# Attention turns of a four-layer transformer kernel: maxima products side by side, transposes last in a turn, the first maxima spread anew

## The chip, the cores and the metric

One Trainium2 chip, all 8 cores, one program on each. Every core works alone: cores 0 to 3 take the first batch item, 4 to 7 the second, each with another order of tokens and heads, and each writes a quarter of the last layer's rows. There is no exchange between cores. The metric is the device time of the slowest core in microseconds (us), the median of several runs.

## The reference

Four transformer blocks over x of shape 2 x 1024 x 288 in fp32, 16 heads of 18, hidden width 1152:

```python
ada = silu(c) @ W_ada + b_ada                 # six vectors: shift, scale, gate, twice
h = modulate(layernorm(x), shift_msa, scale_msa)
qkv = h @ W_qkv + b_qkv
attn = softmax(q * scale @ k^T)               # per head, 1024 x 1024
x = x + gate_msa * (attn @ v @ W_proj + b_proj)
h = modulate(layernorm(x), shift_mlp, scale_mlp)
x = x + gate_mlp * (gelu(h @ W_fc1 + b_fc1) @ W_fc2 + b_fc2)
```

In layers 0, 1 and 3 each of the two sequences attends over its 1024 tokens. (Layer 2, CROSS in the code, splits them over groups and has a code path of its own, which the change leaves alone.) The last layer computes a quarter of the queries on each core.

## The kernel before

Each layer goes through queries and keys, attention, projection and the two products of the MLP. The attention of layers 0 and 1 is cut into nine **passes**, the last layer's into four, and a pass into eight **turns**, one for each block of 128 keys (`kc`). The first two passes of layers 0 and 1 have half the units, so their 16 turns are half-turns; turns 16 to 71 are full ones. A full turn is, on TensorE:

- four score products (L1648, `ps<-q_stack,k_stack`, 118 rows by 512 columns, bf16), written to three PSUM banks in rotation and exponentiated by ScalarE (L989);
- the *auxiliary* items, which go in a ring over two pairs of PSUM banks (3 and 4, 5 and 6). Item n waits until item n-2 was read (`aux_free`);
- `weigh_values`, the product of the previous turn's exponentials with V (L1662, four output tiles of 32 rows side by side, fp32).

The exponentials need the row maxima of the scores ahead of time, so an auxiliary item of kind **max** computes raw scores for a later pass (L1617, `ps<-k_stack,q_stack`, two 54-row products on two row groups of the array at once) and VectorE reduces the 1024 columns of a bank pair (L1251, `maxima<-ps`). In `("max", p, i)` p is the pass and i the unit. After the last one of a pass VectorE forms `neg_max` (L1254), an item **split** transposes it (L1624), VectorE makes two bf16 parts of it (L1261, L1263), and SyncE sends them by DMA (L646, `q_stack<-neg_parts`) into rows of the stacked queries. The first scores of that pass wait for these rows (L1642, `neg_rows_loaded`). An item **output** transposes the finished heads of a stage (L1628) for VectorE to divide (L1269 to L1281).

The stacked keys and queries of the later heads come by SyncE's DMA (L602) behind the first split; the first max item of a pass waits for its group of heads (`stack_loaded`).

`aux_plan` (L188) writes the order out: `first` ahead of turn 0, then a list of items for each turn. The function `_` of TensorE emits a turn; before the change it puts the first half of the list between the score pairs and the rest after them, then the weighing. Half-turns with more than one item run each max product twice (`times`), and a split there has eight empty products of `keep_awake` (L1378) ahead of it. Below T0, T1 and so on are turns, M2.0 is `("max", 2, 0)`.

Of the kernel before, what the change touches and what calls it, by code (L numbers as in the profile page):

```python
# [42 lines left out]
TT = T // P  # L43
# [141 lines left out]
    return 16 * n  # L185


def aux_plan(l):  # L188

    if l == CROSS:  # L190
        return [], [], []
    stream = [[("max", p, i) for i in range(n)] for p, n in enumerate(MAX_UNITS[l])]

    spare = 4 if l == LAST else 2
    first = stream[0] + [("split", 0)] + stream[1][:spare]
    left, turns, due = sum(stream[1:], [])[spare:], [], None
    for p, (stage, _, _, _) in enumerate(PASSES[l]):
        for kc in range(TT):
            items = []
            if due is not None:  # L200
                items.append(("split", due))
                due = None
            n = MAX_UNITS[l][min(p + 1, len(stream) - 1)] // TT if kc < TT - spare else MAX_UNITS[l][-1] // TT
            for item in left[:n]:
                items.append(item)
                if item[2] == MAX_UNITS[l][item[1]] - 1:
                    due = item[1]
            del left[:n]
            if kc == 2 and p > 0 and stage != PASSES[l][p - 1][0]:
                items.append(("output", PASSES[l][p - 1][0]))  # L210
            turns.append(items)
    assert not left and due is None
    return first, turns, [("output", STAGES[l] - 1)]
# [71 lines left out]
def build_program(nc, x_in, cond, ada_w, ada_b, ln_rows, w_qkv, w_qkv_x, w_proj, w_proj_x, w_proj_c,  # L285
# [113 lines left out]
    with ExitStack() as ctx:  # L399
# [948 lines left out]
        def _(pe):  # L1348
# [26 lines left out]
            def keep_awake(bank, n):  # L1375

                for _ in range(n):
                    nc.tensor.matmul(ps[:, bank, 0:P], ident[:], ident[:], start=True, stop=True)  # L1378
# [17 lines left out]
            for l in range(L):  # L1396
# [196 lines left out]
                if l != CROSS:  # L1593
# [3 lines left out]
                    def auxiliary(item, times=1):  # L1597
                        n = count[0]
                        count[0] += 1
                        bank = 3 + 2 * (n % 2)  # L1600
                        if n < 2:

                            pe.wait_ge(rest_done, before("parts", l) + NM - 1 + n)
                        else:
                            pe.wait_ge(aux_free, aux + n - 1)
                        if item[0] == "max":


                            _, p, i = item
                            s, _, t0, t1 = PASSES[l][p]  # L1610
                            pair, t, half = i // (2 * (t1 - t0)), t0 + i // 2 % (t1 - t0), i % 2
                            h0 = s * STAGE_HEADS[l] + 2 * pair
                            if i == 0:
                                group = group_of(l, h0)
                                pe.wait_ge(stack_loaded[group], loads(l, group))
                            for j, r in list(enumerate((slice(0, TERMS), slice(LOW, SROWS)))) * times:
                                ins = nc.tensor.matmul(ps[:, bank + j], q_of(l, r, h0 + j, slice(t * P, (t + 1) * P)),  # L1617
                                                       k_stack[r, h0 + j, half * HALF:(half + 1) * HALF], start=True, stop=True)
                        elif item[0] == "split":
                            m = MAX_UNITS[l][item[1]]  # L1620
                            if times > 1:
                                keep_awake(bank + 1, 8)
                            pe.wait_ge(neg_max_ready, before("pass", l) + item[1] + 1)
                            ins = nc.tensor.transpose(ps[0:m, bank, 0:P], neg_max[:, item[1] % 2, 0:m], ident[:])  # L1624
                        else:
                            pe.wait_ge(o_copied, outputs + item[1] + 1)
                            for t in range(tiles):
                                ins = nc.tensor.transpose(ps[:, bank, t * P:(t + 1) * P], o_T[:, item[1] % 2, t * P:(t + 1) * P], ident[:])  # L1628
                        ins.then_inc(aux_ready, 1)
# [49 lines left out]
                    keep_awake(2, 10)  # L1679
                    for turn, items in enumerate(turns):  # L1680
                        n = PASS_UNITS[l][turn // TT]
                        mid = (len(items) + 1) // 2


                        times = 2 if n < GH // UNIT_PARTS[l] and len(items) > 1 else 1
                        for k in range(n):
                            scores(turn, k)
                            if k == n // 2 - 1:
                                for item in items[:mid]:
                                    auxiliary(item, times)  # L1690
                        for item in items[mid:]:
                            auxiliary(item, times)
                        if turn > 0:
                            weigh_values(turn - 1)
                    weigh_values(len(turns) - 1)
                    for item in after:
                        auxiliary(item)
# [144 lines left out]
```

## Time and profile before

| | us |
|---|---|
| median of 3 runs (1107.09 to 1109.64) | 1107.48 |
| profiled execution, own time | 1104.92 |
| its span, core 6 of 8 (others 1090.2 to 1102.6) | 1103.1 |
| TensorE busy | 959.7 (87%) |
| VectorE busy | 667.0 (60%) |
| ScalarE busy | 510.5 (46%) |
| chain of work that ended last: TensorE, VectorE, DMA | 69%, 14%, 9% of the span |
| attention, turns 0 to 71, of layer 0 | 90.3 to about 294 |
| the same of layer 1 | 435.7 to about 639 |
| attention of the last layer, 32 turns | 1019.3 to about 1066 |

In the timeline a row is a run of equal instructions on one engine: start, the time from the first start to the last end, and their number. The start-to-start distance of two rows is what a step costs its engine. "[0.57 <-DVE maxima L1251]" behind a row is idle time ahead of it and what ended it.

### The profile page before, as it was taken

The page shows a single profiled execution, that of the slowest core. Times are in us where ns is not written, and L with a number is a line of the kernel's source. Part 1 is how long each engine was busy: PE and PEld are TensorE (multiplying, and loading weights), DVE is VectorE, ACT ScalarE, POOL GpSimd, SP SyncE. Part 2 cuts the span into 40 slices and gives each one's busy share as a digit, 9 for nine tenths or more (in the row PEclk, how much of TensorE's full clock was granted, in tenths as well). Part 3 has the DMA queues.
Part 4 walks back from the last instruction along what each step waited for, and adds up shares of the span by engine and source line. Part 5 has one row for each costly group of instructions (what it writes and reads, how often), then busy time and mean ns, then how long its engine had stood idle before and what let it go on. Part 6 is the DMA issues. An engine that isn't in the chain of part 4 may idle for free.

```text
span 1103.1 us, 15467 instructions; the slowest of 8 cores (1090.2 to 1103.1 us)
## 1 busy us (share of the span) xinstructions
PE 959.7 (87%) x6210; PEld 556.4 (50%) x6210; DVE 667.0 (60%) x1090; ACT 510.5 (46%) x906; POOL 207.8 (19%) x211
## 2 busy tenths in 40 slices
PE   1768999999879997999999989995689989984987
PEld 1553222222368874222222267884578778872346
DVE  4556888887293766788888365561512373755823
ACT  1423476777722542457777844511122233440763
POOL 2006710000020002660000000003592000003740
PEclk9978999999999998999999999997555699995998
DMA  7264510000230046621000054019420400035400
GB/s 159 62 201 137 148 66 1 1 1 1 55 117 1 1 81 193 178 93 34 1 2 1 1 135 55 1 36 185 91 77 1 118 34 1 1 94 168 129 17 11
DMA packets 33883, 74.20 MB, mean 67 GB/s; under 512 B 5587, under 2 KB 9887, under 8 KB 33812
## 3 DMA queue, kind: packets, MB, share of 16 engines
q1 hardware_dynamic: 28020, 56.01, 18.9%
q0 software_dynamic: 5792, 17.21, 6.9%
q8 instruction: 49, 0.80, 0.3%
q14 instruction: 22, 0.18, 0.1%
HBM read 56.74 MB, written 16.31 MB: 66 GB/s over the span
## 4 chain that ended last, share of the span: by engine, by line
PE 69%; DVE 14%; DMA 9%; SPq 3%; ACT 3%; issue 2%; POOL 1%; DVEq 0%; POOLq 0%; ACTq 0%
PE ps L1405 13%; PE ps L1662 12%; PE ps L1648 12%; PE ps L1617 8%; DVE maxima L1251 5%; PE ps L1530 3%; PE ps L1758 3%; PE ps L1760 3%; PE ps L1759 3%; DMA k_stack<-parts_scratch 2%; PE ps L1391 2%; PE ps L1378 2%; DMA parts_scratch<-parts 2%; PE ps L1544 1%; DMA c_v<-heads_scratch 1%
## 5 line engine op out<-in xcount | busy, mean ns | idle before, releaser
L1251 DVE TENSOR_REDUCE maxima<-ps 128x2 f32<-128x1024 f32 x288 | 340.3, 1221 | 89.2 <-PE ps L1617 89.0
L989 ACT ACTIVATE prob<-ps 128x512 f32<-128x512 f32 x576 | 308.5, 601 | 153.4 <-PE ps L1648 151.8
L1662 PE MATMUL ps<-prob,V 128*32 128x512 f32 (+1 forms) x1280 | 173.5, 562 | 0.7 <-ACT prob L989 0.4
L1648 PE MATMUL ps<-q_stack,k_stack 118*128 118x512 bf16 x512 | 162.5, 386 | 6.5 <-ACT prob L989 4.5
L1648 PEld LDWEIGHTS ps<-q_stack,k_stack 118*128 118x128 bf16 x512 | 38.5, 97 | 179.3 <-ACT prob L989 127.3
L1617 PE MATMUL ps<-k_stack,q_stack 54*128 54x512 bf16 x592 | 107.9, 390 | 12.0 <-DMA k_stack<-parts_scratch 8.1
L1008 ACT ACTIVATE hid<-ps 128x512 f32<-128x512 f32 (+1 forms) x63 | 35.7, 567 | 88.9 <-PE ps L1405 77.1
L1758 PE MATMUL ps<-w_hi,hid_hi 128*128 128x288 f32 x234 | 71.3, 305 | 0.0
L1760 PE MATMUL ps<-w_lo,hid_hi 128*128 128x288 f32 x234 | 69.0, 295 | 0.0
L1759 PE MATMUL ps<-w_hi,hid_lo 128*128 128x288 f32 x234 | 69.0, 295 | 0.0
L1617 PEld LDWEIGHTS ps<-k_stack,q_stack 54*128 54x128 bf16 x592 | 24.5, 93 | 86.0 <-issue 59.4
L1314 DVE TENSOR_TENSOR hid_lo<-hid,hid_hi 128x512 fp32r<-128x512 f32 (+1 forms) x63 | 40.8, 652 | 35.0 <-ACT hid_hi L1013 34.9
L1405 PE MATMUL ps<-hT_hi,w_hi 128*128 128x512 f32 (+1 forms) x126 | 50.4, 400 | 13.0 <-ACT hid L1008 7.8
L1205 DVE TENSOR_TENSOR x<-x,ps 128x288 f32<-128x288 f32 x50 | 22.0, 452 | 54.9 <-PE ps L1761 47.2
L1391 PE MATMUL ps<-ident,H 128*128 128x128 f32 (+1 forms) x228 | 34.2, 310 | 23.9 <-DVE H L1113 23.9
L880 ACT CAST hT_hi<-ps 128x512 fp32r<-128x512 f32 (+1 forms) x40 | 21.0, 566 | 72.5 <-PE ps L1391 72.4
L1662 PEld LDWEIGHTS ps<-prob,V 128*32 128x32 f32 x1280 | 27.3, 108 | 45.3 <-issue 25.4
L1405 PE MATMUL ps<-hT_lo,w_hi 128*128 128x512 f32 (+1 forms) x126 | 48.9, 388 | 0.0
L707 POOL TENSOR_SCALAR mods<-mods 128x576 f32<-128x576 f32 x2 | 3.3, 1658 | 241.4 <-DMA mods<-mods_scratch 241.4
L1405 PE MATMUL ps<-hT_hi,w_lo 128*128 128x512 f32 (+1 forms) x126 | 48.8, 387 | 0.0
L780 POOL DMA_DIRECT2D raw<-w_proj x3 | 2.6, 859 | 237.7 <-DMA parts_scratch<-parts 237.7
L685 POOL TENSOR_TENSOR w_lo<-raw,w_hi 128x768 fp32r<-128x768 f32 (+1 forms) x24 | 45.9, 1912 | 2.0
(177 smaller groups left out, 1645.8 us busy)
## 6 DMA issues: line engine op xcount, KB each, us to landing
k_stack<-parts_scratch SPq DMA_DIRECT2D x48, 216.0 KB
q_stack<-parts_scratch SPq DMA_DIRECT2D x32, 216.0 KB
ada_tile<-ada_w SPq DMA_DIRECT2D x3, 1944.0 KB
raw<-w_fc POOLq DMA_DIRECT2D x12, 432.0 KB, 4.1
parts_scratch<-parts SPq DMA_DIRECT2D x16, 288.0 KB
raw<-w_fc POOLq DMA_DIRECT2D x12, 384.0 KB, 5.3
raw<-w_qkv SPq DMA_DIRECT2D x8, 432.0 KB, 12.5
heads_scratch<-stage SPq DMA_DIRECT2D x6, 504.0 KB
```

Of the source, the lines that this page charges most:

```text
L685: nc.gpsimd.tensor_tensor(lo, src, hi.bitcast(F32), ALU.subtract).then_inc(pool_chain, 1)
L989: nc.scalar.activation(prob[:, turn % 2, k], ps[:, u % 3], ACT.Exp, scale=ATTN_SCALE).then_inc(exp_done, 1)
L1251: nc.vector.reduce_max(dst, ps[:, bank:bank + 2], AX_X).then_inc(aux_free, 1)
L1314: nc.vector.tensor_tensor(hid_lo[:, i % FC, 0:width], hid[:, i % 2, 0:width], hid_hi[:, i % FC, 0:width].bitcast(F32), ALU.subtract).then_ ...
L1391: ins = nc.tensor.transpose(dst, src, ident[:])
L1405: ins = nc.tensor.matmul(dst, s, m, start=(n == 0), stop=(n == len(stationary) - 1))
L1617: ins = nc.tensor.matmul(ps[:, bank + j], q_of(l, r, h0 + j, slice(t * P, (t + 1) * P)), k_stack[r, h0 + j, half * HALF:(half + 1) * HALF] ...
L1648: ins = nc.tensor.matmul(ps[:, u % 3, j * width:(j + 1) * width], k_stack[0:SROWS, head, kc * P:(kc + 1) * P], q_of(l, slice(0, SROWS), he ...
L1662: ins = nc.tensor.matmul(ps[TILE_HEADS * j:TILE_HEADS * (j + 1), 7, 0:width], V[:, kc, head * VW:head * VW + TILE_HEADS], prob[:, turn % 2 ...
L1758: nc.tensor.matmul(bank, hid_hi[:, c, cols], w2_hi[:, c], start=(c == 0), stop=False)
L1759: nc.tensor.matmul(bank, hid_lo[:, c, cols], w2_hi[:, c], start=False, stop=False)
L1760: nc.tensor.matmul(bank, hid_hi[:, c, cols], w2_lo[:, c], start=False, stop=False)
```

## The change

It has four parts. In a turn all max items now stand together between the score pairs (in the middle of the turn), and the others (split, output) behind the weighing. In `aux_plan` the items of the first pass are spread by a table: one in T0, T1, T3 and T4, two in T2, and two in each turn from T5 on, so that from M2.0 on each stands one turn earlier than before. A split stands behind the max items of its turn. The empty products ahead of a split in half-turns are gone.

```diff
+FIRST_SINGLE = (0, 1, 3, 4)
+    full = MAX_UNITS[l][-1] // TT
...
-            items = []
-            if due is not None:
-                items.append(("split", due))
-                due = None
-            n = MAX_UNITS[l][min(p + 1, len(stream) - 1)] // TT if kc < TT - spare else MAX_UNITS[l][-1] // TT
-            for item in left[:n]:
-                items.append(item)
+            n = 1 if p == 0 and kc in FIRST_SINGLE else full
+            items, split = left[:n], due
+            due = None
+            for item in items:
                 if item[2] == MAX_UNITS[l][item[1]] - 1:
                     due = item[1]
             del left[:n]
+            if split is not None:
+                items.append(("split", split))
...
-                            if times > 1:
-                                keep_awake(bank + 1, 8)
...
-                        mid = (len(items) + 1) // 2
+                        row_groups = [item for item in items if item[0] == "max"]
                         for k in range(n):
                             scores(turn, k)
                             if k == n // 2 - 1:
-                                for item in items[:mid]:
+                                for item in row_groups:
                                     auxiliary(item, times)
-                        for item in items[mid:]:
-                            auxiliary(item, times)
                         if turn > 0:
                             weigh_values(turn - 1)
+                        for item in items[len(row_groups):]:
+                            auxiliary(item, times)
```

In the listings below L1617, L1624, L1628, L1648 and L1662 of before are L1620, L1625, L1629, L1649 and L1663 of the change.

TensorE, T5 and T6 of layer 0. Before:

```order
164 L1648 MATMUL ps<-q_stack,k_stack 128x512
165 L1378 MATMUL ps<-ident 128x128 x8
166 L1624 MATMUL ps<-ident,neg_max 8x128
167 L1617 MATMUL ps<-k_stack,q_stack 128x512 x4
168 L1648 MATMUL ps<-q_stack,k_stack 128x512
169 L1617 MATMUL ps<-k_stack,q_stack 128x512 x4
170 L1662 MATMUL ps<-prob,V 32x512 x2
```

That is T6, with split 1 and M2.0, M2.1 (each product twice). With the change the same items stand in T5:

```order
160 L1649 MATMUL ps<-q_stack,k_stack 128x512
161 L1620 MATMUL ps<-k_stack,q_stack 128x512 x8
162 L1649 MATMUL ps<-q_stack,k_stack 128x512
163 L1663 MATMUL ps<-prob,V 32x512 x2
164 L1625 MATMUL ps<-ident,neg_max 8x128
```

M2.0 and M2.1 have moved from T6 to T5 and ahead of split 1; the empty products are gone.

TensorE, T21 and T22 of layer 0, full turns. Before, T22 holds split 3:

```order
248 L1648 MATMUL ps<-q_stack,k_stack 128x512 x2
249 L1624 MATMUL ps<-ident,neg_max 16x128
250 L1617 MATMUL ps<-k_stack,q_stack 128x512 x2
251 L1648 MATMUL ps<-q_stack,k_stack 128x512 x2
252 L1617 MATMUL ps<-k_stack,q_stack 128x512 x2
253 L1662 MATMUL ps<-prob,V 32x512 x4
```

With the change it is in T21:

```order
227 L1649 MATMUL ps<-q_stack,k_stack 128x512 x2
228 L1620 MATMUL ps<-k_stack,q_stack 128x512 x4
229 L1649 MATMUL ps<-q_stack,k_stack 128x512 x2
230 L1663 MATMUL ps<-prob,V 32x512 x4
231 L1625 MATMUL ps<-ident,neg_max 16x128
```

The two pairs of max products have become one run of four, and the transpose stands last.

TensorE, T18 of layer 0, the turn with output 0. Before:

```order
228 L1648 MATMUL ps<-q_stack,k_stack 128x512 x2
229 L1617 MATMUL ps<-k_stack,q_stack 128x512 x4
230 L1648 MATMUL ps<-q_stack,k_stack 128x512 x2
231 L1628 MATMUL ps<-ident,o_T 128x128 x4
232 L1662 MATMUL ps<-prob,V 32x512 x4
```

With the change:

```order
214 L1649 MATMUL ps<-q_stack,k_stack 128x512 x2
215 L1620 MATMUL ps<-k_stack,q_stack 128x512 x4
216 L1649 MATMUL ps<-q_stack,k_stack 128x512 x2
217 L1663 MATMUL ps<-prob,V 32x512 x4
218 L1629 MATMUL ps<-ident,o_T 128x128 x4
```

Here the max products stood together before too; the output's transposes have moved behind the weighing.

## Rows read from the trace of the kernel before

**Rows 1.** Windows of core 6: window, its length, busy of each engine, PEclk, DMA

```profile
90.30:133.50 43.20, 41.60 (x220) 11.68 (x219) 31.62 (x32) 18.90 (x32) 31.02 (x30) 1.00 0.53 150
133.50:293.00 159.50, 151.46 (x882) 36.67 (x880) 117.96 (x132) 119.20 (x230) 7.45 (x8) 1.00 0.05 17
```

**Rows 2.** Timeline of TensorE, a plain full turn and the next one's start

```profile
202.70 0.61 PE L1648 MATMUL ps<-q_stack,k_stack 118*128 118x512 bf16 x2
203.24 0.39 PE L1617 MATMUL ps<-k_stack,q_stack 54*128 54x512 bf16 x2
203.56 1.07 PE L1662 MATMUL ps<-prob,V 128*32 128x512 f32 x8
204.56 0.60 PE L1648 MATMUL ps<-q_stack,k_stack 118*128 118x512 bf16 x2
```

**Rows 3.** Timeline of TensorE, the output turn T18 of layer 0

```profile
139.07 0.60 PE L1648 MATMUL ps<-q_stack,k_stack 118*128 118x512 bf16 x2
139.61 0.60 PE L1617 MATMUL ps<-k_stack,q_stack 54*128 54x512 bf16 x4
140.15 0.60 PE L1648 MATMUL ps<-q_stack,k_stack 118*128 118x512 bf16 x2
141.32 0.66 PE L1628 MATMUL ps<-ident,o_T 128*128 128x128 f32 x4 [0.57 <-DVE maxima L1251]
141.91 1.07 PE L1662 MATMUL ps<-prob,V 128*32 128x512 f32 x8
```

**Rows 4.** Timeline of VectorE in the same turn

```profile
140.04 2.36 DVE L1251 TENSOR_REDUCE maxima<-ps 128x2 f32<-128x1024 f32 x2 [0.54 <-PE ps L1617]
142.60 0.52 DVE L1281 TENSOR_TENSOR H<-ps,inv_den 128x144 f32<-128x144 f32 x2
```

**Rows 5.** Timeline of TensorE, then of VectorE: the split in a full turn

```profile
199.46 0.27 PE L1624 MATMUL ps<-ident,neg_max 128*16 128x128 f32 x1 [0.37 <-DVE neg_max L1254]
199.66 0.39 PE L1617 MATMUL ps<-k_stack,q_stack 54*128 54x512 bf16 x2
...
200.08 0.28 DVE L1263 TENSOR_TENSOR neg_parts<-ps,neg_parts 16x128 bf16<-16x128 f32 x1
```

**Rows 6.** Timeline of TensorE, T17: second score pair behind ScalarE's copy

```profile
137.04 0.78 PE L1648 MATMUL ps<-q_stack,k_stack 118*128 118x512 bf16 x2
```

**Rows 7.** Timeline of TensorE, turns with no max item, T67 and T68

```profile
282.00 0.82 PE L1648 MATMUL ps<-q_stack,k_stack 118*128 118x512 bf16 x3
...
284.40 0.82 PE L1648 MATMUL ps<-q_stack,k_stack 118*128 118x512 bf16 x3
```

**Rows 8.** Timeline of TensorE, layer 1: T5, the empty products and M2.0, T8

```profile
444.35 0.39 PE L1648 MATMUL ps<-q_stack,k_stack 118*128 118x512 bf16 x1
...
446.53 1.95 PE L1378 MATMUL ps<-ident 128*128 128x128 f32 x16
...
449.74 0.61 PE L1617 MATMUL ps<-k_stack,q_stack 54*128 54x512 bf16 x4 [1.15 <-DMA k_stack<-parts_scratch]
...
454.82 0.39 PE L1648 MATMUL ps<-q_stack,k_stack 118*128 118x512 bf16 x1
```

**Rows 9.** Timeline of SyncE's queue: issues of the second head group, layers 0 and 1

```profile
89.57 1.88 SPq L602 DMA_DIRECT2D k_stack<-parts_scratch  x4
...
436.17 2.54 SPq L602 DMA_DIRECT2D k_stack<-parts_scratch  x4
```

**Rows 10.** Timeline of VectorE, then TensorE, layer 0: split 1 and T8

```profile
103.33 0.28 DVE L1261 CAST neg_parts<-ps 8x128 bf16<-8x128 f32 x1 [2.09 <-PE ps L1624]
...
109.97 0.38 PE L1648 MATMUL ps<-q_stack,k_stack 118*128 118x512 bf16 x1 [1.60 <-DMA q_stack<-neg_parts]
```

**Rows 11.** Windows of core 6 ahead of attention, layer 0

```profile
76.90:83.70 6.80, 3.41 (x22) 1.79 (x20) 5.91 (x6) 1.00 (x3) 1.56 (x2) 1.00 0.66 202
83.70:90.50 6.80, 6.09 (x26) 4.66 (x26) 3.25 (x6) 0.00 (x0) 4.60 (x5) 0.50 0.23 82
```

**Rows 12.** Timeline of TensorE, the last layer's split in T4

```profile
1025.60 0.27 PE L1624 MATMUL ps<-ident,neg_max 128*8 128x128 f32 x1 [0.40 <-DVE neg_max L1254]
```

## The prediction

> **What bounds the kernel now.** I read the page first: TensorE is busy 87% of the span and holds 69% of the chain of work that ended last, so I went on with the windows of the attention stages and then with TensorE's timeline turn by turn. In the full turns of layer 0 it is busy 151.46 of 159.50 us at the full granted clock (1.00, the 2.4 GHz level), ScalarE 119.20 and VectorE 117.96 [rows 1]. So the order in which TensorE takes its work sets the turn, and the reader is to see in the timeline what each step costs it from start to start. In a plain turn a pair of scores takes 0.54, one max item 0.32, the weighing 1.00 [rows 2]: 2 x (0.54 + 0.32) + 1.00 = 2.72 us. Layer 1 repeats this 345 us later. The sum below is made against the profiled execution's own 1104.92 us, which lies 2.56 below the median of the runs shown, 1107.48; I put the difference on that median, since it is what will be measured.
>
> **1. Max items side by side.** The output turn already has them so: two items, four products, in 0.54 (139.61 to 140.15) [rows 3], against 2 x 0.32 apart [rows 2]. One change between the two ways of using the array is saved, 0.10 a turn; the plain turn becomes 3 x 0.54 + 1.00 = 2.62. T16 to T60 are 45 turns, 6 of them output turns that have it already: 39 x 0.10 = -3.9 a layer.
>
> **2. VectorE behind it.** Two reductions take 2.36 [rows 4], so 2.62 still leaves 0.26, but the ring is tight. In a turn that starts at 0 the first item starts at 0.54 and its reduction 0.43 later (139.61, 140.04), at 0.97; the second reduction starts at 2.15. A product that waits for a reduction starts 1.28 after the reduction's start (140.04, 141.32) [rows 3, 4]: the next turn's second item at 3.43, where it would like 2.62 + 0.76 = 3.38. It waits 0.05 in every second turn, three or four times in eight turns: 5.6 x 0.15 = +0.85 a layer.
>
> **3. Outputs behind the weighing.** Before, an output turn costs 0.54 x 3, the wait 0.57 and the rest up to 142.91: 3.84 [rows 3]. Now the wait is covered by the weighing: 2.62 + 0.59 for the transposes (141.32 to 141.91) = 3.21. What is late next is the ring: VectorE takes the output only when the second reduction is over, at 3.35, and needs about 0.8 (142.40 to 143.12 and the start [rows 4]), so the next turn's second item may start at about 4.2 and would like 3.97: +0.25. 3.46 against 3.84, six times: -2.3 a layer.
>
> **4. Splits behind the weighing.** Before, a split costs a wait of 0.37 and 0.20 for itself [rows 5], 0.64 over a plain turn with the displaced start. Now `neg_max` is long there, but the transpose (0.20) stands at 2.62, VectorE reads it at 3.35 and is done with both parts 0.65 later, and the next turn's items wait 0.07 and 0.35 for bank pairs: 0.67. So the wait only moves: 5 x 0.03 = +0.15 a layer. The DMA of its rows has time: the next pass starts some 5 us behind the cast, as before.
>
> **5. ScalarE's copy.** In the turn behind each stage's end the second score of the second pair starts late by 0.17 (0.78 in place of 0.61) [rows 6], since ScalarE copies the heads ahead of the exponentials. With the max items in one piece the second pair starts 0.22 later in the turn and the copy 0.10 earlier: 6 x 0.17 = -1.0 a layer.
>
> **6. The end of the list.** Pass 8's last max items leave T61 for T60, so one turn becomes a turn without them, 2.40 [rows 7], bound by ScalarE: -0.3. The output in T66 was hidden in ScalarE's wait and now stands at the end: +0.45. One split alone: no change.
>
> Items 1 to 6 are -3.9 + 0.85 - 2.3 + 0.15 - 1.0 + 0.15 = **-6.05 a layer, -12.1 for layers 0 and 1**.
>
> **7. The half-turns T8 to T15.** A max item, run twice, takes 0.54, so a half-turn is 2 x (0.32 + 0.54) + 1.00 = 2.70 and becomes 2.59 with four items' products in one run. Over eight: -0.85. The empty products ahead of split 2 go: those ahead of split 1 took 1.79 (from 446.53, the row's 1.95 less the overlap of its last product with the next [rows 8]): -1.8. Against that the ring: +0.25 in small waits and about +0.5 behind the split. -1.9 a layer, **-3.7** for two.
>
> **8. The half-turns T0 to T7: a new wait.** M2.0 is the first that needs the second group of heads, and it moves to T5. In layer 1 these loads land just at 449.74, where M2.0 waited for them 1.15 us already [rows 8], 11.0 after their last issue ended (436.17 + 2.54) [rows 9]. In the new order M2.0 is due 0.32 into T5, which starts at 444.35 + 0.65 (T2 has one more item, run twice): 445.3. It waits **4.4 us**, and behind it in TensorE's queue stand its half-turn's second score, the weighing and split 1, for which VectorE, SyncE's rows and T8 wait. After 449.74 the rest of the turn takes 0.97 + 0.32 + 0.98 = 2.27, so split 1 comes at 452.0. In 76.90 to 83.70 TensorE worked 3.41 of 6.80 us and was then granted 0.50 (1.2 GHz) for 6.80, in 108.3 to 110.0 it idled 1.60 and kept 1.00 [rows 11, 10, 1]; 4.4 is over both, so I count one stretch at the lower level, up to 1.3: split 1 at 453.3, against 448.3. Two more half-turns, with the split's own 0.20, give T8 at about 459.0, against 454.82: **+4.2**. The removed 1.79 and the old wait are in this difference. In layer 0 the loads were issued by 91.45 [rows 9] and land, by the same 11.0, at 102.5; M2.0 is due at 100.0 and waits 2.5. Split 1 comes at 104.8, with the lower clock 106.2, its cast 0.3 later, and the rows need 6.64 from cast to T8 (103.33, 109.97 [rows 10]): T8 between 111.7 and 113.2, I take 112.5 against 109.97, **+2.5**. Together **+6.7**.
>
> The Trainium skill (TensorE: Matmul & The Clock Gate, HAM oscillation) says that a wait for data of this kind brings the array back throttled, and that this can recur at each wait. By it the fall is sure in both layers, which is what the sum has; without a fall the sum would be 1 to 2 us lower.
>
> **9. The last layer.** One max item a turn, which stays where it is. Only splits and outputs move. Three splits lose a wait of 0.40 [rows 12], the outputs change by less than 0.1: **-1.1**.
>
> **Sum**: -12.1 - 3.7 + 6.7 - 1.1 = -10.2 us: 1094.7 on the profiled execution, **1097.3** on the median. Everything outside attention is hidden from the change: the next stage starts when the last output is divided, and POOL has nothing to do in the full turns (7.45 busy [rows 1]), so no weight becomes late.
>
> **Bounds.** Item 8 from +4 (loads land on time for layer 0, no clock fall) to +9 (rows late in both, two stretches lower). Items 2, 3 and 4 rest on waits of 0.05 to 0.35 that come out of differences: none at all gives 4 us less, all a tenth larger than computed gives 3 to 4 more. Item 5 may be nothing: +2. That is 1090 to 1103 for this case.
>
> **Rivals.** *VectorE takes over the turn.* If the bank pair written second comes free later than I count, TensorE waits each turn for what it saved; the turn stays at 2.72, items 1 and 5 give nothing: -10.2 + 7.8 + 2.0 = -0.4, about 1107. For it: the distance is 0.05 by item 2. Against it: a wait of 0.05 in one turn makes the turn longer and so removes the next one. The Trainium skill (TensorEngine Tiling (Array Packing), PSUM Bottleneck) warns of just this, that with row tiles the reading of PSUM becomes the limit; the rows have 2.36 against 2.62.
>
> *The clock stays down.* After the new wait in T5 TensorE remains at the lower level through the following half-turns, now without empty products. Each costs 2.6 more. Beyond the stretch counted, four such turns over both layers take the whole gain, and all eleven in each layer give +57, near 1150: slower. For it: the 6.80 us at 0.50 that followed a half idle stretch. Against it: T0 to T15 ran at 1.00 from end to end, the wait of 1.60 among them.
>
> *Less than said*: the ring's waits behind splits and outputs are twice mine and T8 later still, half the gain, 1102.
>
> **Chances.** Forecast 0.70, VectorE 0.13, half the gain 0.13, clock 0.04. A measurement of this kernel tells a change from none at about 0.3%, 3.3 us. Faster by more than that: forecast, half the gain: 0.82 (a little taken off at the edge); within: 0.14; slower: 0.04. The range, 1090 to 1106, takes in the forecast's bounds and half the gain, and nearly reaches the VectorE case.
>
> **What would show it.** TensorE's timeline: a plain turn of 2.62 to 2.67 with four max products in a row; output turn 3.2, the turn behind it near 2.9; the row of M2.0 in T5 of layer 1 with 4 us idle and the DMA of k_stack as its releaser, and 2.5 in layer 0; split 1 later than before by 2 to 5 us, the clock at 0.50 for one stretch there; T16 of layer 1 later than before, T16 of layer 0 about where it was, both attentions shorter by 4 to 6 us in all. A plain turn of 2.7 or more, VectorE without idle time, or several half-turns at 0.50 would prove it wrong; M2.0 without a wait would prove item 8 wrong.

## The result and the profile after

The change takes 1099.07 us (median of 4 runs, 1095.79 to 1100.44) against 1108.56 for the kernel before (4 runs, 1107.09 to 1115.22). The ratio is 0.9894 with a 95% interval of 0.9853 to 0.9936, so it is faster, by 7 to 16 us; the medians alone differ by 9.5 us (quotient 0.9914). Ratios here are taken over the executions without a die at a lower granted clock and medians over all, and the two can differ by some 0.3%. The profiled execution took 1095.79, its slowest core (2) spans 1094.0 against 1103.1.

The page of the changed kernel, its busy times and, out of the costliest groups, the max products:

```profile
PE 950.8 (87%) x6162; PEld 546.5 (50%) x6162; DVE 664.6 (61%) x1090; ACT 516.2 (47%) x906; POOL 208.4 (19%) x211
...
L1620 PE MATMUL ps<-k_stack,q_stack 54*128 54x512 bf16 x608 | 98.2, 394 | 19.9 <-DMA k_stack<-parts_scratch 11.8
```

The shares are what they were; the second row has the news: TensorE stood idle 11.8 us ahead of max products, for the loads of the stacked keys, where it was 8.1 before. TensorE's timeline, core 2, a turn with max items alone (T17, from 139.06), the output turn T18 (from 141.67), T19 and the start of T20:

```profile
139.06 0.60 PE L1649 MATMUL ps<-q_stack,k_stack 118*128 118x512 bf16 x2
139.60 0.60 PE L1620 MATMUL ps<-k_stack,q_stack 54*128 54x512 bf16 x4
140.13 0.61 PE L1649 MATMUL ps<-q_stack,k_stack 118*128 118x512 bf16 x2
140.67 1.07 PE L1663 MATMUL ps<-prob,V 128*32 128x512 f32 x8
141.67 0.60 PE L1649 MATMUL ps<-q_stack,k_stack 118*128 118x512 bf16 x2
142.21 0.62 PE L1620 MATMUL ps<-k_stack,q_stack 54*128 54x512 bf16 x4
...
144.29 0.66 PE L1629 MATMUL ps<-ident,o_T 128*128 128x128 f32 x4
144.79 0.60 PE L1649 MATMUL ps<-q_stack,k_stack 118*128 118x512 bf16 x2
145.32 0.39 PE L1620 MATMUL ps<-k_stack,q_stack 54*128 54x512 bf16 x2
145.86 0.39 PE L1620 MATMUL ps<-k_stack,q_stack 54*128 54x512 bf16 x2 [0.15 <-DVE H L1284]
...
147.71 0.60 PE L1649 MATMUL ps<-q_stack,k_stack 118*128 118x512 bf16 x2
```

T17 takes 141.67 - 139.06 = 2.61, where a plain turn took 2.72 [rows 2]. The output turn takes 3.12 in place of 3.84 [rows 3] and hands a part on: the second max item of T19 waits for VectorE's work on the output (L1284), start to start 0.54 instead of 0.22, and T19 takes 2.93 (median of the cores). The turn with the split, T21, and its follower T22 on the same core:

```profile
150.32 0.61 PE L1649 MATMUL ps<-q_stack,k_stack 118*128 118x512 bf16 x2
...
152.95 0.28 PE L1625 MATMUL ps<-ident,neg_max 128*16 128x128 f32 x1
153.06 0.60 PE L1649 MATMUL ps<-q_stack,k_stack 118*128 118x512 bf16 x2
153.71 0.89 PE L1620 MATMUL ps<-k_stack,q_stack 54*128 54x512 bf16 x4
...
156.06 0.60 PE L1649 MATMUL ps<-q_stack,k_stack 118*128 118x512 bf16 x2
```

The transpose has no wait ahead of it now and costs 0.11 from its start to the next scores, 0.20 ahead of max products before [rows 5]; the four max products behind it take 0.82 to the next scores in place of 0.54, waiting for bank pairs. T21 takes 2.74, T22 3.00. All that was to be seen in T5 is in TensorE's timeline of layer 0, core 2:

```profile
98.62 0.39 PE L1649 MATMUL ps<-q_stack,k_stack 118*128 118x512 bf16 x1
103.96 1.89 PE L1620 MATMUL ps<-k_stack,q_stack 54*128 54x512 bf16 x8 [4.95 <-DMA k_stack<-parts_scratch]
105.78 0.61 PE L1649 MATMUL ps<-q_stack,k_stack 118*128 118x512 bf16 x1
106.32 1.92 PE L1663 MATMUL ps<-prob,V 128*32 128x512 f32 x4
108.17 0.38 PE L1625 MATMUL ps<-ident,neg_max 128*8 128x128 f32 x1
...
115.08 0.38 PE L1649 MATMUL ps<-q_stack,k_stack 118*128 118x512 bf16 x1 [1.20 <-DMA q_stack<-neg_parts]
```

M2.0 waits 4.95 us for its keys, then the weighing takes 1.92 where it takes 1.05 at the full clock (e3 below): the granted clock was at its lower level. The windows of that stretch (length, busy of PE, PEld, DVE, ACT, POOL, then PEclk and DMA):

```profile
98.70:102.10 3.40, 0.32 (x1) 0.02 (x1) 0.16 (x1) 0.60 (x1) 2.61 (x2) 1.00 0.59 204
102.10:108.90 6.80, 4.94 (x15) 0.90 (x15) 2.64 (x4) 0.60 (x1) 6.09 (x6) 0.50 0.36 100
```

TensorE did almost nothing up to 102.10 and was granted 0.50 (1.2 GHz) for the next 6.80 us, as [rows 11] had it ahead of attention. T8 (115.08) then waits 1.20 more for the rows of split 1. And the last layer, which the prediction had shorter, has waits it did not have, in T12 and T24 (core 2, TensorE's timeline, then windows behind both waits):

```profile
1026.46 0.39 PE L1620 MATMUL ps<-k_stack,q_last 54*128 54x512 bf16 x2 [1.40 <-DMA q_last<-parts_scratch]
...
1027.11 1.08 PE L1663 MATMUL ps<-prob,V 128*32 128x256 f32 x8
...
1046.79 0.60 PE L1649 MATMUL ps<-q_last,k_stack 118*128 118x256 bf16 x4 [1.89 <-DMA q_last<-neg_parts]
```

```profile
1027.10:1030.60 3.50, 3.50 (x24) 0.90 (x23) 2.67 (x4) 1.75 (x3) 3.06 (x4) 0.51 0.19 26
1047.50:1051.00 3.50, 3.50 (x24) 1.07 (x16) 0.00 (x0) 2.45 (x6) 1.53 (x3) 0.52 0.00 0
```

Behind both the granted clock fell again (0.51 and 0.52), and the weighing took 1.08 where 0.64 is usual in this layer. In this execution T24 waits on every core, 1.33 to 2.01, and five of the eight cores have such a stretch behind a wait in the last layer; with the kernel before none has.

The table gives stretches of attention for the kernel before, the change and all experiments, each read from the profiled execution as the distance between the first score products of two turns ("end" is the last score product), median of the eight cores; the first number is layer 0, the second layer 1.

| kernel | T0 to T5 | T5 | T6 to T8 | T8 to T16 | T16 to T61 | T61 to end | last layer |
|---|---|---|---|---|---|---|---|
| before | 8.65, 8.65 | 1.95, 1.95 | 8.3, 8.4 | 23.5, 23.5 | 133.4, 133.4 | 25.8, 25.8 | 45.4 |
| the change | 9.3, 9.3 | 9.6, 8.2 | 5.9, 5.7 | 21.4, 21.4 | 125.1, 125.1 | 25.8, 25.8 | 49.7 |
| e1, pairs only | 8.7, 8.7 | 1.95, 1.95 | 8.1, 8.1 | 23.1, 23.1 | 131.5, 131.5 | 26.2, 26.2 | 45.6 |
| e2, last layer back | 9.3, 9.3 | 8.2, 9.0 | 6.0, 5.7 | 21.4, 21.4 | 125.1, 125.1 | 25.8, 25.8 | 45.5 |
| e3, loads | 9.4, 9.3 | 2.7, 2.7 | 7.3, 5.9 | 22.1, 21.4 | 125.1, 125.1 | 25.8, 25.8 | 45.4 |
| e7, table back | 8.7, 8.7 | 1.95, 1.95 | 12.7, 10.3 | 22.1, 22.1 | 127.7, 127.6 | 26.9, 26.9 | 48.0 |
| e9, e2 and e3 | 9.3, 9.3 | 2.7, 2.7 | 6.4, 5.8 | 21.4, 21.4 | 125.1, 125.1 | 25.8, 25.8 | 45.6 |
| e4, products once | 8.9, 8.9 | 8.1, 8.8 | 5.3, 5.3 | 19.7, 20.2 | 125.2, 125.1 | 25.8, 25.8 | 46.6 |
| e5, empties back | 9.3, 9.3 | 11.7, 10.0 | 6.0, 5.7 | 23.0, 23.0 | 125.1, 125.1 | 25.8, 25.8 | 46.7 |
| e6, outputs ahead | 9.3, 9.4 | 8.7, 7.6 | 5.8, 5.7 | 21.4, 21.4 | 127.6, 127.6 | 25.8, 25.8 | 45.9 |
| e10, e9 and e4 | 8.9, 8.9 | 2.3, 2.3 | 6.4, 5.4 | 20.2, 19.7 | 125.2, 125.2 | 25.8, 25.8 | 45.7 |
| e11, the change again | 9.3, 9.4 | 7.8, 7.6 | 5.5, 5.9 | 21.4, 21.4 | 125.1, 125.1 | 25.8, 25.8 | 46.5 |

The full turns repeat to 0.1 us on every core; the stretches that wait for transfers (T5, T6 to T8, the last layer) differ by a few us from core to core and from run to run. The core spans of one execution differ by more than 10 us (before: 1090.2 to 1103.1), so a part is read here from its stretch, and the whole from the ratios.

### The profile page after: what moved, and what is told of

It is laid out like the page before. It is cut to its first block, busy times and chain, and to the rows that moved or that the text cites. A ratio compares the mean times of both kernels' runs of the same rounds, so it can differ in the third digit from the quotient of the medians.

```text
span 1094.0 us, 15375 instructions; the slowest of 8 cores (1083.7 to 1094.0 us)
## 1 busy us (share of the span) xinstructions
PE 950.8 (87%) x6162; PEld 546.5 (50%) x6162; DVE 664.6 (61%) x1090; ACT 516.2 (47%) x906; POOL 208.4 (19%) x211
## 4 chain that ended last, share of the span: by engine, by line
PE 62%; DVE 17%; DMA 11%; SPq 4%; ACT 3%; issue 2%; POOL 1%; DVEq 0%; POOLq 0%; ACTq 0%
PE ps L1408 14%; PE ps L1663 11%; PE ps L1649 10%; DVE maxima L1254 7%; PE ps L1620 6%; DMA k_stack<-parts_scratch 3%; PE ps L1533 3%; PE ps L1759 3%; PE ps L1761 3%; PE ps L1760 3%; PE ps L1394 2%; DMA parts_scratch<-parts 2%; SPq L605 2%; ACT prob L992 2%; PE ps L1547 1%
## 5 line engine op out<-in xcount | busy, mean ns | idle before, releaser
L992 ACT ACTIVATE prob<-ps 128x512 f32<-128x512 f32 x576 | 313.9, 598 | 145.4 <-PE ps L1649 143.6
L1663 PE MATMUL ps<-prob,V 128*32 128x512 f32 (+1 forms) x1280 | 175.7, 568 | 0.5 <-ACT prob L992 0.4
L1649 PE MATMUL ps<-q_stack,k_stack 118*128 118x512 bf16 x512 | 160.5, 386 | 9.2 <-ACT prob L992 6.1
L1620 PE MATMUL ps<-k_stack,q_stack 54*128 54x512 bf16 x608 | 98.2, 394 | 19.9 <-DMA k_stack<-parts_scratch 11.8
L1649 PEld LDWEIGHTS ps<-q_stack,k_stack 118*128 118x128 bf16 x512 | 36.4, 97 | 153.6 <-ACT prob L992 132.5
L1620 PEld LDWEIGHTS ps<-k_stack,q_stack 54*128 54x128 bf16 x608 | 24.6, 94 | 93.4 <-issue 41.5
L1663 PEld LDWEIGHTS ps<-prob,V 128*32 128x32 f32 x1280 | 27.5, 108 | 58.0 <-ACT prob L992 35.7
L1208 DVE TENSOR_TENSOR x<-x,ps 128x288 f32<-128x288 f32 x50 | 22.0, 452 | 53.5 <-PE ps L1762 47.2
L1272 DVE RECIPROCAL inv_den<-ps 128x16 f32<-128x16 f32 (+1 forms) x20 | 5.0, 248 | 68.2 <-PE ps L1629 68.1
```

Of the source, the lines that this page charges most:

```text
L992: nc.scalar.activation(prob[:, turn % 2, k], ps[:, u % 3], ACT.Exp, scale=ATTN_SCALE).then_inc(exp_done, 1)
L1649: ins = nc.tensor.matmul(ps[:, u % 3, j * width:(j + 1) * width], k_stack[0:SROWS, head, kc * P:(kc + 1) * P], q_of(l, slice(0, SROWS), he ...
L1663: ins = nc.tensor.matmul(ps[TILE_HEADS * j:TILE_HEADS * (j + 1), 7, 0:width], V[:, kc, head * VW:head * VW + TILE_HEADS], prob[:, turn % 2 ...
```

## Experiments

My theory: the full turns gain by the items side by side and by the transposes behind the weighing, and two losses go against it, M2.0 in T5 ahead of its loads, and, in the last layer, the late split. The rival for the first loss: that the split comes too late for its rows whatever M2.0 does. The rival for the second: transfers that happened to lie badly.

**e1, pairs only.** The kernel before, with

```diff
-                        mid = (len(items) + 1) // 2
+                        mid = len([item for item in items if item[0] != "output"])
```

> The kernel before with one part of the change: max items of a turn stand together between the score pairs; the split stays ahead of them in the same place, an output behind the second score pair and ahead of the weighing, the table and the empty products as before. If the gain of the full turns comes from the items side by side (one change of the array's use saved, 0.10, and ScalarE's copy covered, 0.17 to 0.3), a plain turn is 2.61, an output turn stays 3.84 and a split turn becomes 3.25: eight turns 22.75 in place of 23.70, T16 to T61 about 128.0 in place of 133.4. If it comes from the transposes behind the weighing, T16 to T61 stays over 132. In both cases T0 to T16 is 41 to 43 and the last layer 45 to 46, as before. The whole: 1097 to 1098 by the first, 1106 by the second, against 1108.6.

The ratio to before is 0.9993 (0.9964 to 1.0021) at 1105.2 us, T16 to T61 131.5. That stretch was expected at 128.0, or over 132 by the other case; it lies between and nearer the second. The plain turn is 2.61 and the output turn 3.84 as expected, but the split turn takes 3.90 and not 3.25. TensorE's timeline of e1, core 4, shows why:

```profile
151.66 0.27 PE L1624 MATMUL ps<-ident,neg_max 128*16 128x128 f32 x1 [0.48 <-DVE neg_max L1254]
151.86 0.39 PE L1617 MATMUL ps<-k_stack,q_stack 54*128 54x512 bf16 x2
152.61 0.39 PE L1617 MATMUL ps<-k_stack,q_stack 54*128 54x512 bf16 x2 [0.36 <-DVE neg_parts L1263]
```

The transpose waits 0.48 for `neg_max` as before (0.37 in [rows 5]), and with both items right behind it the second one waits 0.36 more, for VectorE's parts. So side by side alone saves the 0.10 of a plain turn and loses most of it at the splits: 133.4 to 131.5. The 3.8 us of two layers are not shown by the ratio, whose interval holds them and no change alike. Of the 8.3 us that the full turns of a layer win with the change, 6.4 need the later place of split and output as well.

**e6, outputs ahead.** The change, with the outputs back ahead of the weighing; the splits stay behind it.

```diff
+                        for item in items[len(row_groups):]:
+                            if item[0] == "output":
+                                auxiliary(item, times)
                         if turn > 0:
                             weigh_values(turn - 1)
                         for item in items[len(row_groups):]:
-                            auxiliary(item, times)
+                            if item[0] == "split":
+                                auxiliary(item, times)
```

> The change with the outputs ahead of the weighing again, splits behind it. By the ring, the output turn is 3.84 again and the one behind it 2.61, against 3.12 and 2.93: 0.40 more in eight turns, 2.4 from T16 to T61, and T66 2.40 in place of 2.89, so +1.9 a layer, +3.8 for two. If covering the wait of 0.57 by the weighing brought all of it, the pair of turns is 0.57 or more longer, T16 to T61 3.4 or more.

T16 to T61 takes 127.6 against 125.1, 0.4 for each of six outputs. TensorE's timeline of e6, core 0, has the wait back:

```profile
143.23 0.66 PE L1629 MATMUL ps<-ident,o_T 128*128 128x128 f32 x4 [0.55 <-DVE maxima L1254]
```

The output turn takes 3.84 and the one behind it 2.61, together 6.45; with the change 3.12 + 2.93 = 6.05. What is left of the 8.3 is then the splits: 8.3 - 1.9 (e1) - 2.5 (e6) = 3.9. The turns bear it out: a split turn and its follower take 3.90 + 2.61 = 6.51 in e1 and 2.74 + 3.00 = 5.74 in the change, five times 0.77. No run puts the split behind the second score pair but ahead of the weighing, so how much of this needs the weighing ahead of it is open. One execution of e6 took 1103.78.

**e7, the table back.** The change, with one item in each of the turns T0 to T5. Every later item and every split in layers 0 and 1 then stands one turn later than in the change.

```diff
-FIRST_SINGLE = (0, 1, 3, 4)
+FIRST_SINGLE = (0, 1, 2, 3, 4, 5)
```

> The change, with the first pass's items spread as before (one in each of T0 to T5, M2.0 in T6), all else kept, the split last in T6. If the table alone made the early half-turns longer, T0 to T6 is back at 10.6, T6 to T8 takes 8 to 10 (cast about 3.4 into T6, rows 5 to 6.6 behind it), T8 to T16 21.4, and T0 to T16 is 41 to 43, under the kernel before. If the place of the split is the cause, T6 to T8 takes over 12 and T0 to T16 stays at 45. T16 may wait up to 3 us for the rows of split 2, now in T14. The whole 1093 to 1096 by the first.

A miss: 1093 to 1096 was expected. The ratio is 0.9983 (0.9937 to 1.0029) at 1111.98. T5 is without its wait (1.95), as expected, but T6 to T8 grow to 12.7 and 10.3. Two waits make them: M2.0, now in T6 and without the empty products ahead of it, still waits for its keys on every core (1.23 to 5.16), and T8 waits for the rows of split 1 (1.13 to 3.87). And the last turn of a full pass takes 3.54, where the turn behind a split takes 3.00 in the change: TensorE's timeline, core 5, from that turn's weighing to the first scores of the next pass.

```profile
153.14 1.07 PE L1663 MATMUL ps<-prob,V 128*32 128x512 f32 x8
154.69 0.59 PE L1649 MATMUL ps<-q_stack,k_stack 118*128 118x512 bf16 x2 [0.48 <-DMA q_stack<-neg_parts]
```

The scores wait 0.48 for the rows of their split. So the table is not a part by itself: it buys the turn in which a split may stand last. What T5 costs is the price of that, and it must be attacked at the loads.

**e3, loads.** The change, with the loads behind split 0 in another order: heads 2 and 3 of keys and queries first, on a semaphore of their own, for which M2.0 waits; the rest after them. (`loads` counts the other half alone.)

```diff
-                    for block in late[2 * p:2 * p + 2]:
-                        load_block(block)
+                    if p == 0 and l < LAST:
+                        for some in ((0,), (2,)):
+                            for block in late[0:2]:
+                                load_block(block, some)
...
-                                pe.wait_ge(stack_loaded[group], loads(l, group))
+                                if l < LAST and h0 == 2:
+                                    pe.wait_ge(pair_loaded, 64 * (l + 1))
+                                else:
+                                    pe.wait_ge(stack_loaded[group], loads(l, group))
```

> The change, with the second head group of layers 0 and 1 loaded heads 2 and 3 first, under a semaphore of their own, so that M2.0 waits for half the bytes. If T5's wait is for these loads alone, it falls from 3 to 8 us to under 2, T0 to T16 from 44 to 46 to about 41 to 42, and the whole is 5 to 8 us under the change. If the time at T8 is set by the rows of split 1 anyway, because the transpose stands last in its turn, T6 to T8 grows by what T5 loses and the whole stays within 2 us of the change.

The ratio is 0.9799 (0.9772 to 0.9826), at 1084.65. T5 takes 2.70 on every core and in both layers. TensorE's timeline of e3, core 2, T5 and T8 of layer 0:

```profile
98.06 1.04 PE L1630 MATMUL ps<-k_stack,q_stack 54*128 54x512 bf16 x8
99.03 0.39 PE L1659 MATMUL ps<-q_stack,k_stack 118*128 118x512 bf16 x1
99.35 1.05 PE L1673 MATMUL ps<-prob,V 128*32 128x512 f32 x4
100.33 0.27 PE L1635 MATMUL ps<-ident,neg_max 128*8 128x128 f32 x1
...
108.46 0.58 PE L1659 MATMUL ps<-q_stack,k_stack 118*128 118x512 bf16 x1 [2.33 <-DMA q_stack<-neg_parts]
108.97 1.89 PE L1630 MATMUL ps<-k_stack,q_stack 54*128 54x512 bf16 x8
```

M2.0 has its keys at once, and split 1 starts at 100.33 in place of 108.17. T8 still waits 2.33 on this core, though the transpose was 8 us ago: the rival has a share in layer 0, where the rows of split 1 meet the other loads (T0 to T16 takes 39.1 to 45.0 over the cores). In layer 1 it has next to none: T6 to T8 is 5.9, the longest wait of T8 0.88. The wait in T5 is shown as the cause of what the half-turns lost: T0 to T16 takes 42.5 (layer 0) and 42.6 (layer 1) with the kernel before, 46.0 and 45.0 with the change, and 41.5 and 39.4 with e3.

**e2, the last layer back.** The change, but in the last layer the split stands first in a turn and all items are emitted ahead of the weighing, as before.

```diff
-                items.append(("split", split))
+                items.insert(0 if l == LAST else len(items), ("split", split))
...
+                        if l == LAST:
+                            row_groups = items[:(len(items) + 1) // 2]
```

(The rest of the items then goes ahead of `weigh_values` in that layer.)

> The change, with the last layer's order put back (split ahead of the max item in the middle of the turn, outputs where they were). If that layer got longer because a split at the end of its turn sends the rows of the maxima and the loads behind them too late, its attention goes from 48 to 50 back to 45.4, with T12, T16 and T24 without a wait, and the whole is 3 to 4 us under the change. If the transfers there were slowed by something else (the weights that POOL loads, which now stand elsewhere against attention), the waits stay and so does the time.

The ratio is 0.9914 (0.9878 to 0.9949), at 1096.05, no different from the change, where 3 to 4 us less had been expected. The last layer takes 45.5, no core over 46.9; in the change's first profile 49.7, no core under 48.3. The waits of T12, T16 and T24 are gone, and no core has a stretch at the lower clock behind a wait in this layer.

**e11, the change again.** Nothing is edited: the spread of the last layer is the question.

> The change once more, unaltered, beside the others. If the last layer's waits (T12, T16, T24) follow from the order, its attention takes 48 to 50 again. If they depend on where the transfers of the moment lie, it takes 45 to 48, and T24 need not wait. T16 to T61 125.1 in both layers, T5 with waits of 3 to 8 us again, the ratio 0.987 to 0.992.

The ratio is 0.9871 (0.9846 to 0.9897), at 1094.45. The last layer takes 46.5 (44.3 to 48.9 over the cores), so 3.2 of the 4.3 us in the first profile did not return. T24 waits on no core this time, T12 on six; on four cores the lower clock follows a wait. The seven kernels with the split behind the weighing have medians of 45.4 to 49.7, and each has a core at 47.8 or more; the five with it in the old place (before, e1, e2, e9, e10) have 45.4 to 45.7, and no core over 47.2. So the late split makes the layer liable to late transfers and gains nothing on the median.

**e9, both.** e2 and e3 in one kernel.

> The change with both mends: heads 2 and 3 loaded first under their own semaphore, and the last layer's order put back. If T5's wait and the late rows of the last layer are two separate losses, they add: T5 2.7, T0 to T16 39 to 43, the last layer 45.4, the whole 2 to 4 us under the run with the loads alone (0.9799 of before), so 0.976 to 0.978, about 1082. If the last layer's gain was an accident of that run, the ratio stays at 0.980.

The ratio is 0.9781 (0.9742 to 0.9821) at 1088.44. TensorE's timeline of e9, core 2, has the last layer's old wait:

```profile
1012.75 0.27 PE L1635 MATMUL ps<-ident,neg_max 128*8 128x128 f32 x1 [0.40 <-DVE neg_max L1264]
```

The last layer is 45.6 on the median. Against e3 the gain of 0.0018 lies inside both intervals, so what the last layer's part is worth in the whole is not settled.

**e4, products once.** The change, with the max products of the half-turns run once.

```diff
-                        times = 2 if n < GH // UNIT_PARTS[l] and len(items) > 1 else 1
+                        times = 1
```

> The change with the half-turns' max products run once, not twice. TensorE needs 0.32 + 0.54 + 0.32 + 1.00 = 2.18 for such a turn, VectorE 2.36. If the ring is as reckoned (the second item may start 1.28 behind the start of its bank pair's reduction, so that two turns together take 4.85), half-turns alternate and average 2.42, T8 to T13 takes 12.1 in place of 13.1, and behind the split the rows set T16: T8 to T16 20.3 to 20.8 in place of 21.4. If VectorE is the bound with a wait in each turn, the average is 2.67 or more. If the clock needs the doubled products, some half-turns take over 3.5 at 0.50.

One run, 1089.67. T8 to T16 takes 19.7 and 20.2 against 21.4, a little under what was expected. A window of these half-turns, core 5:

```profile
117.00:124.00 7.00, 6.45 (x28) 1.40 (x28) 6.93 (x9) 3.25 (x6) 5.98 (x5) 1.00 0.24 81
```

TensorE is busy 6.45 of 7.00 and granted 1.00; VectorE, at 6.93, now sets the half-turn. TensorE's timeline of e4, core 3, the turn behind split 2, then VectorE's:

```profile
456.34 0.89 PE L1620 MATMUL ps<-k_stack,q_stack 54*128 54x512 bf16 x4 [0.36 <-DVE maxima L1254]
```

```profile
456.77 4.80 DVE L1254 TENSOR_REDUCE maxima<-ps 128x2 f32<-128x1024 f32 x4
```

TensorE waits 0.36 for an earlier reduction, and VectorE then runs four with nothing between, 1.20 each. The second run of a product was time that TensorE had to spare only in part: half-turns of 2.61 go to about 2.40 (2.36 and 2.45 in turn).

**e5, empties back.** The change, with the eight empty products ahead of a split in half-turns again.

```diff
                         elif item[0] == "split":
                             m = MAX_UNITS[l][item[1]]
+                            if times > 1:
+                                keep_awake(bank + 1, 8)
```

> The change with the eight empty products ahead of a split in a half-turn put back, behind the weighing now. They take 1.8 each. If they only cost time, T8 and T16 come later by 1.5 to 1.9 each, T0 to T16 grows by 3.2 to 3.7 in each of layers 0 and 1, the whole by 7. If they keep the clock up after T5's wait, T5 to T8 grows by under 1. T13 should go from 2.74 to 4.5.

Two runs, of which the profiled one took 1105.33. T8 to T16 takes 23.0 (+1.6). TensorE's timeline of e5, core 2, T5 and T8 of layer 0:

```profile
102.37 1.89 PE L1620 MATMUL ps<-k_stack,q_stack 54*128 54x512 bf16 x8 [4.01 <-DMA k_stack<-parts_scratch]
...
106.58 2.83 PE L1381 MATMUL ps<-ident 128*128 128x128 f32 x16
109.25 0.27 PE L1627 MATMUL ps<-ident,neg_max 128*8 128x128 f32 x1
...
117.36 0.38 PE L1651 MATMUL ps<-q_stack,k_stack 118*128 118x512 bf16 x1 [2.64 <-DMA q_stack<-neg_parts]
117.67 1.13 PE L1620 MATMUL ps<-k_stack,q_stack 54*128 54x512 bf16 x8
118.73 0.61 PE L1651 MATMUL ps<-q_stack,k_stack 118*128 118x512 bf16 x1
119.27 1.92 PE L1665 MATMUL ps<-prob,V 128*32 128x512 f32 x4
```

The empties stand behind the wait and not in it; they delay the transpose by 2.67 (106.58 to 109.25), and after the next wait the weighing is at 1.92 again. They are a pure cost here, and that they went is a gain of the change.

**e10, all.** e9 with the products of the half-turns run once.

> Both mends and the half-turns' products once: loads of heads 2 and 3 first, the last layer's order put back, no doubled products. If the half-turns' gain seen alone (T8 to T16 19.7 in place of 21.4, T0 to T5 8.9 in place of 9.3) adds to the mends, T0 to T16 is 37 to 38 in layers 0 and 1, and the ratio to before 0.975. If, with T5's wait gone, the rows of splits 1 and 2 set T8 and T16, T0 to T16 stays at 39 and the ratio at 0.978.

The ratio is 0.9768 (0.9743 to 0.9793) at 1085.48, the fastest of all by its ratio, though its interval overlaps those of e9 and e3. T0 to T16 is 37.9 and 36.2, against 40.1 and 39.2 with e9.

## Why the prediction was right, and where it was not

The forecast case came true in sign and size: 1099.07 against 1097.3, a change of -11.8 us by the ratio and -9.5 by the medians where -10.2 was forecast. That it came so close is in part luck: item 8 was too small in layer 0 and item 9 wrong in sign, items 1 to 6 gave more than forecast and made up for about half, and the rest lies outside attention. By steps, medians of the cores:

| step | predicted | measured |
|---|---|---|
| 1 to 6, T16 to the end, a layer | -6.05 | -8.2 |
| 7, T8 to T16, a layer | -1.9 | -2.1 |
| 8, T0 to T8, layer 0 | +2.5 | +5.7 |
| 8, the same, layer 1 | +4.2 | +4.5 |
| 9, last layer | -1.1 | +4.3; the repeat +1.2 |

- **Item 1** holds: plain turns of 2.61, 2.62 predicted.
- **Item 2** was too large. The ring's wait is not 0.05 in every second turn: plain turns repeat at 2.61. Beyond 0.02 it shows only behind an output and behind a split. So the +0.85 of this step was not there, the largest part of what items 1 to 6 gave beyond their sum.
- **Item 3** holds: 3.12 and 2.93 behind it, 0.83 over two plain turns; 3.46 was the prediction for the two together less a plain turn, that is 0.84 over.
- **Item 4** said that the wait only moves, +0.03 a split. It is a gain: the split cycle costs 0.52 over plain turns (2.74 and 3.00 in place of 2.61 twice) and not 0.67, since the transposes cost 0.11 ahead of scores and 0.20 was taken from [rows 5], where max products follow. That is 0.15 less than forecast for each of five splits. The eight turns from T16 to T24 took 23.70 and take 22.25.
- **Item 5** holds: 2.61 in T17, where it took 2.90, without the 0.17 of [rows 6]; e1 has this gain too. **Item 6**: T61 to the end is 25.8 both times, +0.15 forecast.
- **Item 7** holds, with the split and its small waits as priced. (A half-turn goes from 2.70 to 2.61; the terms as printed add to 2.72, since the weighing takes 0.98 there and not 1.00.)
- **Item 8** had the right mechanism and the right sign. Layer 1 came out at its size, though the wait differs by core (1.82 to 5.68). In layer 0 the size was off: M2.0 waited 3.45 to 4.95, 4.95 on core 2, where 2.5 was predicted, so that T16 came 3.5 later from T0 and not about where it was. Its loads were issued by 91.68 and landed at 103.96, 12.3 later and not 11.0, as SyncE's queue shows, and T5 came earlier against them. T8 then waited 1.20 for its rows as well. The lower clock behind the wait came in both layers, as the prediction had it: of the waits for keys in the sixteen half-turns T5 of the eight cores, fifteen of 3.01 to 5.68 us are each followed by a weighing of 1.52 to 1.92, one of 1.82 us by the usual 1.05. By the Trainium skill (TensorE: Matmul & The Clock Gate, HAM oscillation), a wait for data of about 3 to 5 us between groups of products brings the array back throttled; the fifteen agree. The prediction's ground for it, that T0 to T15 had run at 1.00 with a wait of 1.60, was read from core 6: in the same execution, on other cores, the clock fell behind M2.0's wait of 1.48 in layer 1 of core 1, and of 1.97 in layer 0 of core 4.

```profile
89.39 2.29 SPq L605 DMA_DIRECT2D k_stack<-parts_scratch  x4
```

- **Item 9** failed. The three waits of 0.40 went as said, but the step took the later place of the split for free. SyncE loads the last head group behind split 1, which now stands last in T4, and M3.0 stands where it stood: T12 waits 1.40 for these loads and T24 1.89 for the rows of split 3, on core 2 in the first profile, and the lower clock behind both costs more. I named no work that hid this path, and none did. Part of the 4.3 us belongs to that execution (e11).

The steps give 2 x (-8.2 - 2.1) + 10.2 + 4.3 = -6.1 in the first profile, 4 us short of the forecast, which had put the whole gain in attention. The mean span of the cores fell by 8.3 (1097.8 to 1089.5) and the slowest by 9.1; by means of the cores attention gives -7.1 of the 8.3. The other 1.2 is a sum of stretches outside attention that moved by up to 2.5 us either way (the one from layer 1's attention to the last layer's from 379.8 to 377.3), and its cause is not known.

Of the rivals, *VectorE takes over the turn* is excluded by the 2.61 of a plain turn, but it holds in the half-turns of e4. *The clock stays down* did not happen: behind T5 the clock came back on every core, and in the half-turns it fell once more on one of them, core 0 in layer 0, behind T8's wait of 2.07. That T5's wait was the loss in the half-turns is shown by e3, that late splits are liable in the last layer by e2, e9, e10 and e11 together. The share of the splits in the full turns is a difference of e1 and e6.

## What to carry to other kernels

When work is pulled forward on a bound engine, first ask for the arrival of each operand it needs: here a step moved by one turn met loads 5 us away, and ordering those loads by who needs them first was worth nearly as much again as the whole change (0.9894 to 0.9799). An item that waits for another engine belongs behind the longest work of the turn, but whatever hangs on its result (a DMA queue, a next pass) then has that much less time, so its table must move with it. The fillers tried here stood behind an idle stretch, not in it, and only cost time.

## What was not expected of the hardware

- A 16-row transpose costs 0.11 from its start to the next when score products of the full array follow (152.95 to 153.06), and 0.20 when row-grouped max products follow [rows 5]. A wait ahead of it does not set this: in e9 the transpose at 1012.75 waited 0.40 and has the next scores 0.11 later.
- The length of a wait for DMA did not decide by itself whether the lower clock followed. It did behind 1.40 and 1.89 (last layer, core 2, above), and behind 1.48 in the kernel before (layer 1, core 1); it did not behind 1.60 [rows 10], 1.82 (T5, layer 1, core 2) and 2.59, in TensorE's timeline of e7, core 7, T8 of layer 0:

```profile
111.43 0.38 PE L1649 MATMUL ps<-q_stack,k_stack 118*128 118x512 bf16 x1 [2.59 <-DMA q_stack<-neg_parts]
...
113.02 1.05 PE L1663 MATMUL ps<-prob,V 128*32 128x512 f32 x4
```

- Half-turns kept the granted clock at 1.00 with neither doubled nor empty products (e4, TensorE busy 6.45 of 7.00).
- Eight loads of the stacked keys and queries took 11.0 us from the last issue to their use in one place and 12.3 in another, and the rows of split 1 took 6.9 and 8.1 from transpose to scores (108.17 to 115.08, 100.33 to 108.46).
